# Attention decoder layer: the coarse maxima's second product on 32 rows instead of 64

### What does this kernel compute?

```python
def _L0_xattn_ref(latents, context, Wq, Wk, Wv, Wo):
    H, KV, HD = (16, 4, 96)
    ...
    hidden = jnp.concatenate([context, latents], axis=1)
    ...
    scores = jnp.einsum('bkgqd,bksd->bkgqs', q, k) * scale
    attn = jax.nn.softmax(scores.astype(jnp.float32), axis=-1).astype(q.dtype)
    out = jnp.einsum('bkgqs,bksd->bkgqd', attn, v)
    ...
    return out @ Wo.T
```

### What was edited?

The second of the two products in a unit, of the rest's rows, contracts the first 32 rows of each half (`rest(s)[0]`) where it contracted all 64 (`side(s)`). A matmul of 32 rows uses a quarter of the array's rows. The product of the keys' low part, in the other 32 rows, is so left out of the shifts. The instructions and their order stay as they are.

```diff
-                    for kc, qc in ((KX, QH), (KD, QD)):
+                    for kc, qc, rows in ((KX, QH, side), (KD, QD, lambda s: rest(s)[0])):
                         for s in range(2):
-                            mm = pe.matmul(out[:, s * BANK:s * BANK + n], q[side(s), p % 2, qc, at],
-                                           kx[side(s), pair, kc, c0:c0 + n], start=kc == KX, stop=kc == KD)
+                            mm = pe.matmul(out[:, s * BANK:s * BANK + n], q[rows(s), p % 2, qc, at],
+                                           kx[rows(s), pair, kc, c0:c0 + n], start=kc == KX, stop=kc == KD)
                 mm.then_inc(m_full.sem, 1)
```

### Where does the old version spend its time?

One profiled execution on the slowest core, in us unless ns is written; L12 is line 12 of the kernel. 1 busy time (PEld: TensorE's weight loads), 2 busy tenths in 40 slices (PEclk: granted clock), 3 DMA queues, 4 the chain that ended last, 5 costly groups with the idle time before them and its releaser, 6 DMA issues.

```text
span 1854.3 us, 33965 instructions
## 1 busy us (share of the span) xinstructions
PE 1802.3 (97%) x12264; PEld 1536.0 (83%) x12264; DVE 1236.0 (67%) x2225; ACT 1153.7 (62%) x2000; POOL 731.6 (39%) x760
## 2 busy tenths in 40 slices
PE   7999999999999999899999999999999999999998
PEld 5888888888888788888878888879888788887776
DVE  5766666666666821578865678856788656788555
ACT  5766657666666642357785377774577854778621
POOL 5667758677685541302212112204022230115531
PEclk8999999999999999999999999999999999999999
DMA  5111102110120235410102301104011024200220
GB/s 177 30 29 30 46 11 57 28 28 28 28 57 12 80 146 195 124 32 21 34 27 68 89 5 33 34 24 123 21 28 33 25 66 128 96 16 10 89 94 29
DMA packets 69843, 103.36 MB, mean 56 GB/s; under 512 B 10325, under 2 KB 48597, under 8 KB 68953
## 3 DMA queue, kind: packets, MB, share of 16 engines
q1 hardware_dynamic: 69720, 101.69, 18.2%
HBM read 69.58 MB, written 20.99 MB: 49 GB/s over the span
## 4 chain that ended last, share of the span: by engine, by line
PE 52%; DVE 3%; ACT 3%; issue 2%; SPq 1%; DMA 0%; POOL 0%; ACTq 0%; DVEq 0%; POOLq 0%
PE b_o_ps L1355 16%; PE b_s L1331 14%; PE b_m L1298 4%; PE b_s L1267 3%; PE b_m L1378 3%; PE b_o_ps L1271 3%; PE b_s L1271 2%; PE b_o_ps L1267 2%; DVE b_mx L1579 1%; PE b_m L1290 1%; PE b_o_ps L1402 1%; ACT b_pf L1485 1%; ACT b_pr L1105 1%; ACT b_q L1474 0%; DVE b_kx L1565 0%
## 5 line engine op out<-in xcount | busy, mean ns | idle before, releaser
L1355 PE MATMUL b_o_ps<-b_pr,b_v 64*97 64x512 f32 x2880 | 411.2, 392 | 0.9
L1111 DVE TENSOR_TENSOR b_pr<-b_pf,b_pr 128x1024 fp32r<-128x1024 f32 (+1 forms) x240 | 308.1, 1284 | 121.2 <-ACT b_pr L1105 120.7
L1331 PE MATMUL b_s<-b_q,b_kx 64*128 64x512 f32 (+2 forms) x2400 | 330.8, 396 | 8.6 <-ACT b_pf L1485 4.6
L1485 ACT ACTIVATE b_pf<-b_s 128x1024 f32<-128x1024 f32 (+1 forms) x240 | 245.8, 1024 | 127.1 <-PE b_s L1331 122.3
L1355 PEld LDWEIGHTS b_o_ps<-b_pr,b_v 64*97 64x97 f32 x2880 | 271.6, 159 | 57.3 <-PE b_o_ps L1355 6.4
L1579 DVE TENSOR_REDUCE b_mx<-b_m 128x2 f32<-128x1024 f32 (+1 forms) x256 | 281.1, 1117 | 43.1 <-PE b_m L1298 41.0
L1331 PEld LDWEIGHTS b_s<-b_q,b_kx 64*128 64x128 f32 (+2 forms) x2400 | 240.4, 181 | 62.7 <-ACT b_pf L1485 24.4
L453 PE MATMUL a_ring<-a_xt,w_a 128*128 128x512 f32 x1128 | 278.0, 397 | 0.0
L1105 ACT ACTIVATE b_pr<-b_pf 128x1024 fp32r<-128x1024 f32 (+1 forms) x240 | 254.4, 1060 | 22.3 <-PE b_o_ps L1355 16.3
L453 PEld LDWEIGHTS a_ring<-a_xt,w_a 128*128 128x128 f32 x1128 | 208.2, 190 | 40.9
L509 PE MATMUL a_ring<-a_wo,a_y 128*128 128x512 f32 x768 | 191.1, 397 | 1.3 <-DVE a_y L732 1.3
(11 more groups left out here) (157 smaller groups left out, 2927.4 us busy)
## 6 DMA issues: line engine op xcount, KB each, us to landing
hraw<-in_ctx_t SPq DMA_DIRECT2D x92, 128.0 KB, 2.4
raw_a<-in_w_qkv SPq DMA_DIRECT2D x30, 384.0 KB, 3.2
raw_a<-in_w_o SPq DMA_DIRECT2D x32, 256.0 KB, 2.9
queries<-a_q SPq DMA_DIRECT2D x24, 256.0 KB, 2.0
attended<-b_y SPq DMA_DIRECT2D x32, 192.0 KB, 2.1
y_first<-attended SPq DMA_DIRECT2D x4, 1536.0 KB, 7.1
x_t<-a_xt SPq DMA_DIRECT2D x2, 2048.0 KB, 7.5
b_qraw<-queries SPq DMA_DIRECT2D x32, 128.0 KB, 2.8
```

The source lines that it names most:

```text
L1111: e.tensor_tensor(pr[0:rows, k % LAG, LO, at], pf[0:rows, k % 2, at], f(pr[0:rows, k % LAG, HI, at]), ALU.subtract).then_inc(done.sem, 1)
L1331: mm = pe.matmul(ps_s[0:rows, s * BANK:(s + 1) * BANK], kx[at, p // 2, kc, t0:t0 + rows], q[at, p % 2, qc, :], start=i == 0, stop=i == len ...
L1355: mm = pe.matmul(sum_of(s), v[side(r), slot(2 * (p // 2) + s), a, t, :], pr[side(r), k % LAG, m, s * BANK:(s + 1) * BANK], start=t == 0 an ...
L1485: act.activation(pf[0:rows, k % 2, :], ps_s[0:rows, :], ACT.Exp, scale=SCALE_B).then_inc(exp_done.sem, 1)
```

### What were the times without the change?

| | before |
|---|---|
| time, median of 2 runs | 1854.45 us (1853.06 to 1855.85) |
| profiled execution, its time | 1856.05 us |
| profiled execution, its span | 1854.3 us |
| mean granted TensorE clock | 0.995 |
| TensorE busy with matmuls (PE) | 1802.3 us, 97% |
| TensorE loading weights (PEld) | 1536.0 us, 83% |
| VectorE (DVE) busy | 1236.0 us, 67% |
| ScalarE (ACT) busy | 1153.7 us, 62% |
| GpSimd (POOL) busy | 731.6 us, 39% |
| line 1298, the coarse products of the later passes | 768 matmuls, 111.7 us busy |
| line 1331, the scores | 2400 matmuls, 330.8 us busy |
| line 1355, the values | 2880 matmuls, 411.2 us busy |

### Faster or slower?

The kernel now needs 3.5% more time.

| | before | after |
|---|---|---|
| time, median of 2 runs | 1854.45 us | 1918.41 us (1916.66 to 1920.16) |
| span of the profiled execution | 1854.3 us | 1918.4 us |
| TensorE busy with matmuls | 1802.3 us | 1869.4 us |
| TensorE loading weights | 1536.0 us | 1477.3 us |
| VectorE busy | 1236.0 us | 1240.2 us |

The kernel is slower: ratio 1.0348, 95% interval 1.0323 to 1.0373, 64 us. The number of instructions and the order on every engine are the same (33965 in all), the clock is the same, and the span still goes with TensorE.

A forecast was written before the change was run, and what follows sets the result against it. The prediction took TensorE to bound the stage where the change acts, with no idle time. To 1854 us it added 384 changes of division at 0.13 us, 50 us, giving 1904 us, with a range of 1853 to 1948 us.

The forecast's parts named there:

- What bounds the stage: Attention stage, where the change acts: TensorE bounds, streams without idle time, nothing waits for anything but TensorE's order.
- What fewer rows save: Second product of each unit: still streams 512 (or 322) columns behind the first, so fewer rows save nothing.
- The count of changes: The changed line: 768 matmuls, four a unit, thus 192 units and 384 changes, half to quarter and back.
- The price of one: Each change of the array's division on TensorE: costs between 0.12 and 0.22 us, 0.13 us likeliest.
- The sum: Whole kernel: 384 x 0.13 = 50 us, all on the path, added to 1854 us gives 1904 us.
- The other side: Units' quarters starting at the halves' first rows may follow without emptying the pipeline: 1854 us; within 2% had 0.37.

### Why was the prediction right in its direction and low in its size?

**The main cause.** A unit is four matmuls between the values' and the scores' products. The array works in a division, in halves for 64 rows and, as the runs show, for 33, and in quarters for 32. The changed kernel is 64 us slower because the change saves no time on TensorE and adds changes of division. It saves none, because a matmul takes its time from the columns it streams and not from its rows (64 rows and 322 columns took 307 ns on average, 64 rows and 512 columns 394 ns, 33 rows and 512 columns 393 ns), and it adds 384 changes, from halves to quarters and back in each of 192 units. At each the next weight load waits until the matmuls of the old division have nearly run out, and is then hardly hidden. With 33 rows in place of 32, everything else alike, the kernel took 1855.76 us against 1855.18 us for the kernel before on the same chip; with 32 rows it takes 1918.41 us, against 1854.45 us. With each unit's products done twice, so that the same matmuls could be put in two orders, two further changes a unit cost 75.3 us (1998.11 and 2073.40 us).

**What bounds the stage**: said to be TensorE, without idle time and without a wait for anything but its own order. Right in the main: VectorE, which was busy for 23.08 of 25 us in a stretch of that stage before the change, did not come to bound it (its waits for these products went from 41.0 to 89.1 us in the changed kernel). But not strictly right. At the scores TensorE's load path waited 24.4 us in all for ScalarE before the change, and most units beside the scores lose less than the others (in one read from the timelines 0.20 us, against 0.39 us for one between values), as part of their loss falls into that wait. So not all of it is on the path.

**What fewer rows save**: said to be nothing. Right: a matmul of 33 rows has a mean of 393 ns, one of 64 rows in the same kernel 399 ns, and a load of 32 rows takes 181 ns, one of 64 rows 184 ns.

**The count of changes**: said to be 384. Right: 192 loads of quarters come behind halves and 192 loads of halves behind quarters, each with at least 0.15 us of idle time ahead of it.

**The price of one**: bounded between 0.12 and 0.22 us from a change between halves and the whole array in the trace before, and then taken as 0.13 us on the ground that quarters keep the same two starting rows. The bounds held, and the choice within them was too low. Where a unit stands between values on both sides, 164 of the 192, it loses 0.38 us, 0.19 us a change, and the kernels with two and four changes a unit give 0.179 and 0.196 us. The ground for the low choice found no support: with the short products on rows that no matmul of the unit used, the quarters still waited for the halves, and the unit took 1.21 us instead of 0.46 us, 0.29 us of it in the two changes. The load path of the kernel before showed the wait as well, with 0.38 us of idle time at the change to the whole array.

**The sum**: 50 us were forecast and 64 us measured, 1904 us against 1918.41 us, inside the range of 1853 to 1948 us. Two errors went against each other: at 0.19 us the 384 changes come to 73 us, 23 us more than forecast, and about 9 us of that did not come out in the time, most of it at units beside the scores. The sum came this close partly by luck.

**The other side**, that the array passes from halves to quarters without emptying and the time stays at 1854 us, lay in the outcome within 2%, which had been given 0.37. It fell with the gaps ahead of the loads, 0.37 and 0.25 us in a unit between values.

Two pages of the Trainium skill bear on this. "TensorEngine Tiling (Array Packing)", section Tiling Modes, states that going from one tiling mode to another, not from one tile to another, drains TensorE; by that rule, each unit pays twice, and the trace agrees, with 0.17 to 0.20 us for one. "TensorE: Matmul & The Clock Gate", section The mechanism, states that weight loads are pulled ahead of matmuls under way when their row groups don't conflict or they go to the background buffer. The trace agrees for loads of one division, which ran under the streams ahead (903.34 to 903.78 us before the change). Across a change it doesn't: a load into rows that no matmul of the unit used waited for 0.37 us, and the measurement decides.

**How the units add up, and what isn't settled.** Matmul by matmul, the traces before and after give the loss of every unit, up to the end of the block behind it. The 164 units between values lose 61.9 us, 0.35 to 0.43 us for a single one with 512 columns. The other 28 have scores in front or behind and lose 4.1 us together: 16 of them, in double units with scores on both sides, 0.05 us each, four single ones with scores on both sides 0.47 us, and eight with scores only behind 0.18 us. Together that is 66.0 us; the kernel as a whole lost 64, and where the other 2 us come back wasn't traced. How one change divides between the wait and the bared load can only be read roughly, as the ends of matmuls are modelled in the profile.

### What carries over to other kernels?

Before giving a small product a smaller piece of the array, ask what division its neighbours on TensorE use: if it stands alone among matmuls of another division, it pays two changes, here 0.17 to 0.20 us each, and rows saved give nothing back (33 rows took 393 ns, 64 rows 399 ns, both with 512 columns). Where such a product can't be moved, it may be better to give it one row more than the small piece holds: with 33 rows this kernel kept its time of before. If small pieces are wanted, group all matmuls of one division behind one another, and look at the weight loads in the timeline: a gap ahead of a load of another division than the one before it is the sign, here 0.15 to 0.45 us. Such a gap may already stand in the trace before the change, where the kernel goes from one division to another. Between loads of 64 and 33 rows, both halves, it was 0.02 us in the median.

### What did the runs show of the hardware beyond the forecast?

Matmuls of different divisions don't run side by side even on disjoint rows: two halves on one side and two short products on the other took 0.46 us from start to start as halves (33 rows), and 1.21 us when the short ones were quarters (32 rows). The wait ends at a fixed point: at every change from halves to quarters the first load starts 0.071 to 0.073 us before the last half's modelled end, on the same rows and on others alike, and so it does at the kernel's four changes from halves to the whole array. And two halves on one side with two on the other, issued side after side and not in turn, were as quick as in turn (1855.55 us against 1853.41 us for the kernel before on the same chip, ratio 1.0006).

And the clock can be low while TensorE has work without a break: with the short products as quarters on one side, the granted clock was at its lower level, 1.2 GHz, for 13.7 us in two of four batches, with TensorE busy for all of the 13.70 us, at a cost of 12 us in all. Ahead of the fall stood the batch's first scores and first double unit. In the same kernel with 33 rows it stayed at 1.00 there. What brings the fall about stays open.
